# Softmax denominators of a gated attention layer, loaded in full and inverted in place instead of sent through memory a second time

## What was changed

SyncE takes the six loads of one side of the stacks first, then, behind one wait for the store, four loads of sums and denominators, then the six loads of the other side. All eight rows of each head's denominators are loaded, in the same form as the sums, and DVE inverts them where they lie, in two halves of 128 elements at places 10 and 11. The store of the reciprocals, its wait and the two loads that spread them are gone. GpSimd multiplies by the inverted tile. The statistics of the first layernorm, those of the second and the routing move to other places of the step, and GpSimd takes its power for the first layernorm earlier.

```diff
-        rdb = work[:, 6656:6912]
-        den = work[:, 6912:6976].rearrange("p (s i) -> p s i", s=2)
+        den = work[:, 6656:7168].rearrange("p (s l) -> p s l", s=2)
...
                 raw = att_raw[u].rearrange("b (h x) l -> x (b h) l", x=2 * DH)
-                sp.dma_start(den[:, r], raw[DH].rearrange("a (s i) -> a s i", s=DH)).then_inc(nd_in[r], 16)
                 for b in range(2):
+                    sp.dma_start(den[64 * b:64 * (b + 1), r], raw[DH:2 * DH, HEADS * b:HEADS * (b + 1)]).then_inc(nd_in[r], 16)
                     sp.dma_start(nat[64 * b:64 * (b + 1), r], raw[0:DH, HEADS * b:HEADS * (b + 1)]).then_inc(nd_in[r], 16)
-
-            def reciprocals_out(u):
-
-                sp.wait_ge(S["recip"], u + 1)
-                to = rden_dram[PAIRS * u:PAIRS * (u + 1)].rearrange("a (s i) -> (a s) i", s=DH)
-                sp.dma_start(to, den[:, u % 2]).then_inc(S["rd_out"], 16)
-
-            def reciprocals_in(u):
-
-                sp.wait_ge(S["rd_out"], 16 * (u + 1))
-                if u >= 1:
-                    sp.wait_ge(S["x1_ready"], u)
-                for b in range(2):
-                    src = rden_dram[PAIRS * u + HEADS * b:PAIRS * u + HEADS * (b + 1)].unsqueeze(0).to_broadcast([DH, HEADS, L])
-                    sp.dma_start(rdb[64 * b:64 * (b + 1)], src).then_inc(rdb_in, 16)
 
             def body(s):
                 t = 2 * s.half + s.odd
 
-                if s.on(3):
-                    sums_in(t - 3)
-                if s.on(3):
-                    reciprocals_out(t - 3)
                 if s.on(-1):
                     if t == -1:
                         sp.wait_ge(S["stacks_set"], 2)
                     stack_load(t + 1, 0)
                 if s.on(3):
-                    reciprocals_in(t - 3)
+                    sums_in(t - 3)
                 if s.on(-1):
                     stack_load(t + 1, 1)
...
                 if s.on(1):
                     max_parts(s.tile(1)[0])
+                if s.on(-2):
+                    u, uh, r = s.tile(-2)
+                    rstd(rs1, u, r, S["var1"], S["rstd1"])
                 if s.on(4):
                     u, uh, r = s.tile(4)
                     rstd(rs2, u, r, S["var2"], S["rstd2"])
...
-                    pool.wait_ge(nd_in[r], 48 * (uh + 1))
-                    pool.wait_ge(rdb_in, 32 * (u + 1))
+                    pool.wait_ge(nd_in[r], 64 * (uh + 1))
+                    pool.wait_ge(S["recip"], 2 * (u + 1))
                     link = chain(pool, S["x1_link"], 1, u)
-                    link(nc.gpsimd.tensor_tensor(nat[:, r], nat[:, r], rdb[:], ALU.mult))
+                    link(nc.gpsimd.tensor_tensor(nat[:, r], nat[:, r], den[:, r], ALU.mult))
...
-                    if s.on(3) and at == 4:
+                    if s.on(3) and at in (10, 11):
                         u, uh, r = s.tile(3)
-                        dve.wait_ge(nd_in[r], 48 * (uh + 1))
-                        nc.vector.reciprocal(den[:, r], den[:, r]).then_inc(S["recip"], 1)
+                        dve.wait_ge(nd_in[r], 64 * (uh + 1))
+                        mine = den[:, r, P * (at - 10):P * (at - 9)]
+                        nc.vector.reciprocal(mine, mine).then_inc(S["recip"], 1)
```

More of the change, by code:

```diff
@@ L67, in flamingo_gated_kernel @@
     att_raw = nc.dram_tensor("att_raw", [NT, 2, P, L], F32, kind="Internal").ap()
-    rden_dram = nc.dram_tensor("rden_dram", [NB * HEADS, L], F32, kind="Internal").ap()
     xd = nc.dram_tensor("xd", [ROWS, PW], F32, kind="Internal").ap()
@@ L185, in flamingo_gated_kernel @@
             x_T x_T_copied gu_ready act_T act_T_copied y_ready y_copied biased gate_ready sig_ready act_link
-            act_ready dest_ready wts_link wts_ready exp_w fin_ready rd_out zero_in x_in_next x_in_late setup_link sum_link""".split()
+            act_ready dest_ready wts_link wts_ready exp_w fin_ready zero_in x_in_next x_in_late setup_link sum_link""".split()
         S = {n: sem(n) for n in names}
@@ L191, in flamingo_gated_kernel @@
         o_out = sem("o_out")
-        rdb_in = sem("rdb_in")
         nd_in = [sem(f"nd_in{i}") for i in range(2)]
@@ L505, in body @@
                     scatter_rows(s, (1,))
-                if s.on(-2):
-                    u, uh, r = s.tile(-2)
-                    rstd(rs1, u, r, S["var1"], S["rstd1"])
                 if s.on(-2):
@@ L611, in body @@
                             nc.scalar.copy(osb[:], PV[:]).then_inc(S["o_copied"], 1)
-                        if at == 7 and s.on(4):
+                        if at == 11 and s.on(4):
                             u = s.tile(4)[0]
@@ L653, in route @@
                     done = 9 * u
-                    if at == 10:
+                    if at == 14:
                         dve.wait_ge(S["logits"], u + 1)
                         nc.vector.tensor_tensor(lg[:], RB[:, 0:E], br[:], ALU.add).then_inc(S["route_link"], 1)
-                    if at == 11:
+                    if at == 15:
                         dve.wait_ge(S["route_link"], done + 1)
                         nc.vector.max(best[:], lg[:]).then_inc(S["route_link"], 1)
-                    if at == 12:
+                u, uh, r = s.tile(5)
+                if s.on(5):
+                    done = 9 * u
+                    if at == 0:
                         dve.wait_ge(S["route_link"], done + 2)
@@ L663, in route @@
                         nc.vector.max_index(tidx[:], best[:], lg[:]).then_inc(S["route_link"], 1)
-                    if at == 13:
+                    if at == 1:
                         dve.wait_ge(S["route_link"], done + 3)
@@ L667, in route @@
                                                 ALU.is_equal).then_inc(S["route_link"], 1)
-                    if at == 14:
+                    if at == 2:
                         dve.wait_ge(S["route_link"], done + 4)
@@ L672, in route @@
                         nc.vector.tensor_tensor(tmp[:], hot[:], k_base, ALU.mult).then_inc(S["route_link"], 1)
-                    if at == 15:
+                    if at == 3:
                         dve.wait_ge(S["route_link"], done + 6)
@@ L676, in route @@
                         nc.vector.tensor_reduce(dst[:], tmp[:].rearrange("p k e -> p e k"), AX.X, ALU.add).then_inc(S["route_link"], 1)
[L677 to L681, removed]
+                    if at == 4:
+                        dve.wait_ge(S["route_link"], done + 7)
                         nc.vector.tensor_scalar(pay[:, r, H:PW].bitcast(U32), dst[:], tok_f[:, bass.ds(u, 1)], None, ALU.add)
-                    if at == 1:
+                    if at == 5:
                         dve.wait_ge(S["ranks"], u + 1)
                         nc.vector.tensor_tensor(slot_base[:], RB[:, E:2 * E], e_region, ALU.add).then_inc(S["route_link"], 1)
-                    if at == 2:
-                        dve.wait_ge(S["route_link"], done + 1)
+                    if at == 6:
+                        dve.wait_ge(S["route_link"], done + 8)
                         nc.vector.tensor_tensor(tmp[:], hot[:], slot_base[:].unsqueeze(1).to_broadcast([P, TOPK, E]),
                                                 ALU.mult).then_inc(S["route_link"], 1)
-                    if at == 3:
-                        dve.wait_ge(S["route_link"], done + 2)
+                    if at == 7:
+                        dve.wait_ge(S["route_link"], done + 9)
                         with nc.allow_low_precision("whole numbers under 2 ** 24"):
@@ L714, in body @@
                                                 AX.X, ALU.max).then_inc(S["max_ready"], 1)
-                    if s.on(4) and at == 0:
+                    if s.on(4) and at == 4:
                         u, uh, r = s.tile(4)
@@ L719, in body @@
                         nc.vector.bn_stats(st2[:], xs[:, u]).then_inc(S["stats2_link"], 1)
-                    if s.on(4) and at == 1:
+                    if s.on(4) and at == 5:
                         u, uh, r = s.tile(4)
@@ L723, in body @@
                         nc.vector.bn_aggr(mv2[:, r], st2[:]).then_inc(S["stats2"], 1)
-                    if s.on(-2) and at == 5:
+                    if s.on(-2) and at == 2:
                         u, uh, r = s.tile(-2)
@@ L732, in body @@
                         nc.vector.bn_stats(st1[:], xs[:, u]).then_inc(S["stats1_link"], 1)
-                    if s.on(-2) and at == 6:
+                    if s.on(-2) and at == 3:
                         u, uh, r = s.tile(-2)
@@ L736, in body @@
                         nc.vector.bn_aggr(mv1[:, r], st1[:]).then_inc(S["stats1"], 1)
-                    if s.on(4) and at == 2:
+                    if s.on(4) and at == 6:
                         u, uh, r = s.tile(4)
@@ L741, in body @@
                         nc.vector.tensor_scalar(rs2[:, r, 0:1], mv2[:, r, 1:2], EPS, None, ALU.add).then_inc(S["var2"], 1)
-                    if s.on(-2) and at == 7:
+                    if s.on(-2) and at == 5:
                         u, uh, r = s.tile(-2)
@@ L745, in body @@
```

(8 more changed lines are left out.)

## The program it belongs to

```python
def _L0_xattn_ref(q, k, v, gamma):          # k = v = ctx
    scale = 1.0 / jnp.sqrt(dq)              # 8 heads, dq = 8
    qk = jnp.einsum('bhdq,bhdl->bhql', qh, kh) * scale
    sm = jax.nn.softmax(qk, axis=-1)
    ret = jnp.einsum('bhql,bhdl->bhdq', sm, vh)
    return gamma * ret.reshape(B, Dv, Lq)
...
x = x + jnp.tanh(g_xattn[0]) * _L0_xattn_ref(_layernorm(x), ctx, ctx, gamma)
x = x + jnp.tanh(g_ffn[0]) * _L0_ffn_ref(_layernorm(x), ...)   # router, top 4 of 16, two matmuls per expert
```

## Where the time went without the edit

| | |
|---|---|
| time, median of 3 runs | 698.74 us (696.1 to 700.15) |
| profiled execution, its own time | 688.56 us |
| span of the profile | 686.7 us |
| PE busy / DVE busy / ACT busy / POOL busy | 531.9 / 457.7 / 271.6 / 241.6 us |
| mean granted TensorE clock | 0.805 |
| attention stage, first scores to last sums | about 45 to 370 us of the span |

### One profiled run, no edit

How to read it: one execution, slowest core, us unless ns; L and a number is a source line. 1 busy time by engine, 2 the same in 40 slices (tenths; PEclk the granted TensorE clock), 3 DMA queues, 4 the chain that set the end, 5 groups by cost and what they waited for, 6 DMA issues and landing times.

```text
span 686.7 us, 13237 instructions
## 1 busy us (share of the span) xinstructions
PE 531.9 (77%) x3188; PEld 240.7 (35%) x3189; DVE 457.7 (67%) x1275; ACT 271.6 (40%) x626; POOL 241.6 (35%) x331
## 2 busy tenths in 40 slices
PE   0677687777778787789885189999999999999700
PEld 0112122222222222222222136566665655666400
DVE  3767556666667666566423457887878777878668
ACT  2137445455455555455552023333333333333200
POOL 8222213455345443362433503323332323333300
PEclk9999657788566655665755589999999999999955
DMA  2686334454344453453534422232222222222089
GB/s 78 161 248 185 109 112 133 138 149 147 103 144 150 140 148 85 138 160 123 196 126 157 157 67 88 86 89 67 85 78 86 77 72 94 88 79 81 7 289 322
DMA packets 89244, 86.59 MB, mean 126 GB/s; under 512 B 15961, under 2 KB 79472, under 8 KB 89200
## 3 DMA queue, kind: packets, MB, share of 16 engines
q1 hardware_dynamic: 81248, 68.48, 33.8%
q0 software_dynamic: 6864, 17.32, 6.9%
q10 hardware_dynamic: 1088, 0.26, 0.2%
HBM read 46.94 MB, written 28.19 MB: 109 GB/s over the span
## 4 chain that ended last, share of the span: by engine, by line
PE 45%; DMA 19%; SPq 17%; DVE 10%; issue 5%; ACT 2%; POOL 2%; DVEq 0%; ACTq 0%; POOLq 0%
PE bank L999 18%; SPq L300 10%; PE bank L1018 9%; DMA att_raw<-area 9%; PE bank L880 6%; DMA work<-att_raw 5%; PE bank L890 5%; DVE xs L853 3%; DVE mx L713 3%; PE bank L1009 2%; PE bank L1028 2%; SPq L342 2%; SPq L327 1%; DMA yd<-work,idxc 1%; PE bank L967 1%
## 5 line engine op out<-in xcount | busy, mean ns | idle before, releaser
L713 DVE TENSOR_REDUCE mx<-bank 128x2 f32<-128x512 f32 x256 | 172.6, 682 | 65.0 <-PE bank L897 63.2
L562 ACT ACTIVATE work<-bank 128x512 f32<-128x512 f32 x256 | 151.7, 600 | 149.8 <-PE bank L890 144.3
L890 PE MATMUL bank<-area 64*128 64x256 bf16 x512 | 125.2, 352 | 65.1 <-DVE mx L713 42.6
L999 PE MATMUL bank<-wgu,work 128*128 x316 | 149.1, 594 | 2.4 <-ACT work L629 1.6
L537 POOL DMA_INDIRECT yd<-work,idxc x79 | 77.4, 979 | 180.3 <-DVE work L836 174.3
L897 PE MATMUL bank<-area 62*128 62x256 bf16 x512 | 128.7, 356 | 9.6 <-DMA area<-work 6.2
L880 PE MATMUL bank<-work 128*32 128x256 f32 x1024 | 118.4, 549 | 0.7 <-ACT work L562 0.7
L890 PEld LDWEIGHTS bank<-area 64*128 64x128 bf16 x512 | 35.3, 104 | 180.5 <-ACT work L562 103.1
L1018 PE MATMUL bank<-wdn,work 128*128 x316 | 83.1, 386 | 1.8 <-ACT work L641 1.6
L484 POOL DMA_INDIRECT xd<-pay,slots x64 | 64.7, 1011 | 19.0 <-issue 12.9
L826 DVE TENSOR_TENSOR work<-bank,area 128x512 f32<-128x512 f32 x79 | 54.7, 692 | 21.6 <-PE bank L999 15.0
(11 more groups left out here) (135 smaller groups left out, 560.5 us busy)
## 6 DMA issues: line engine op xcount, KB each, us to landing
area<-work SPq DMA_DIRECT2D x192, 64.0 KB, 2.0
work<-xd SPq DMA_DIRECT2D x79, 136.0 KB, 2.1
wgu<-in_L_ffn_gate_up_proj SPq DMA_DIRECT2D x16, 512.0 KB, 4.1
area<-yd SPq DMA_DIRECT2D x16, 512.0 KB, 8.3
wdn<-in_L_ffn_down_proj SPq DMA_DIRECT2D x16, 256.0 KB, 4.5
att_raw<-area SPq DMA_DIRECT2D x16, 256.0 KB, 4.5
area<-_L_ffn_gate_up_proj_bias SPq DMA_DIRECT2D x8, 512.0 KB, 5.9
xd<-zpay SPq DMA_DIRECT2D x4, 544.0 KB, 5.8
```

Source lines behind the costliest of these rows:

```text
L562: nc.scalar.activation(prob[:, n % HEADS], ST[n % 2][:], ACT.Exp, scale=SCALE).then_inc(S["exp_ready"], 1)
L713: nc.vector.tensor_reduce(mx[:, t % 2, to:to + 2], S1[at % 2][:].rearrange("p (c l) -> p c l", c=2), AX.X, ALU.max).then_inc(S["max_ready" ...
L890: return nc.tensor.matmul(ST[n % 2][:, c * L:(c + 1) * L], stk[lo:lo + 64, u % 4, 1, h, c * P:(c + 1) * P], stk[lo:lo + 64, u % 4, 0, h], ...
L999: ins = nc.tensor.matmul(GU[slot % 2][:], xT[:, slot % 2, c * P:(c + 1) * P], wgu[:, e, c], start=(c == 0), stop=(c == HC - 1))
```

## Forecast, written ahead of the run

The prediction took SyncE's queue order to set the attention stage's pace, with PE limiting the gain. Steps were to give 14 to 18 us, with the tail about 17: 698.7 - 17 = 682 us, range 665 to 699.

## Timing with the edit

The kernel now needs 8.0% less time.

The changed kernel took 638.85 us (median of 4 runs, 632.55 to 644.75) against 697.42 us (4 runs, 687.55 to 700.15). The ratio is 0.920, 95% interval 0.901 to 0.940: 8% faster, 58.6 us by the medians. The ratio leaves out runs more than 1.5% above the fastest of their kernel, so it differs a little from the 0.916 of the medians. The profiled executions lie 51.5 us apart, 688.56 and 637.03 us.

The account below looks back on a forecast made before the run.

Parts of the forecast that it names:

- SyncE's order sets the pace, and its round would lose about 8 us: Attention stage: SyncE's queue, 20.3 us from store to store, sets the pace; losing about 8 us puts it under PE's step.
- most of VectorE's 44.7 us of waiting ahead of the reciprocals would go: Attention steps: reciprocals at the eleventh and twelfth place come long after their data, so most of 44.7 us of stalls goes.
- the reciprocal's size: VectorE in attention: 6.3 ns an element, 0.96 us for 128, twice a tile; 1.6 us more a tile, 25 us over 16.
- The rival by which these reciprocals would hold the maxima and give 708 us: Attention: two 1 us reciprocals hold maxima PE waits for, adding 1.6 us a tile with nothing given back; slower given 0.18.
- the term for the steps: Attention steps: with PE idle 2.5 us in 20, 1 to 1.3 us of each of 14 steps goes, 14 to 18 us.
- the tail, 2 us won: Attention's tail: the trip goes, 1.40 + 2.59 us and two issues, against longer reciprocals; about 2 us won.

## Afterwards

### Why the prediction was right about the direction and wrong about the size

**The main cause.** In the kernel before, a step of the attention stage was a loop that closed through memory, in two ways of nearly the same length, which share the way from the store to the reciprocal. One ran through VectorE: store the raw sums, load the denominators, invert them at place 4 of the step, do the rest of the step, copy the sums, store. In one step of its profile that was 9.5 us to the reciprocal and 11.8 us to the copy, 21.9 us from store to store. The other was SyncE's own queue, which issued or waited without rest, 20.3 us in another step. Behind the reciprocal the chain that ended last took SyncE's way in eight steps and VectorE's in four, 12 us by either. The change opens both. The reciprocals sit at places 10 and 11, behind their data, and SyncE is done 12.6 us after the store. The step fell from 20.55 to 16.93 us, 54.2 us over fifteen steps, and a tail longer by 3.1 us makes it 51.1 of the 51.5 us between the profiled executions. Closing a loop again in the changed kernel takes the gain back, in whole or in part: with the two reciprocals moved forward to places 4 and 5 it took 710.27 us instead of 638.85, and with SyncE loading the sums first and waiting for them 662.83 us.

**What each part is worth.** Built up one part at a time, as ratios to the kernel before:

| kernel | ratio | step, us |
|---|---|---|
| before | 1.000 | 20.55 |
| full denominators and no second trip, routing at its new places; SyncE waits for the loads, reciprocals at places 4 and 5 | 0.980 (0.974 to 0.987) | 19.9 |
| and the reciprocals at places 10 and 11 | 0.956 (0.951 to 0.962) | 18.8 |
| and SyncE no longer waits for the loads | 0.932 (0.926 to 0.938) | 17.6 |
| and six stack loads ahead of the wait for the store (the whole change) | 0.920 (0.901 to 0.940) | 16.9 |

Each step figure is from one profiled execution. The last row isn't clear of noise: its interval touches that of the row above. A step's length from one profile is good to about 0.6 us (the changed kernel with its reciprocals narrowed to one element had the same time and a step of 17.5 us). The parts depend on each other. With the new order of SyncE and the reciprocals put back to places 4 and 5, nothing else, the kernel took 710.27 us, 1.6% slower than before: the new order delays the sums (9.4 us behind the store against 6.95 us with the sums loaded first), which costs next to nothing at place 10 and the whole gain at place 4. With the reciprocal left out of the old kernel, so that VectorE is never held and SyncE waits for the load alone, only 2.2% was won, because SyncE's round took over: PE's waits for its stacks rose from 12.2 to 49.7 us in a stretch of 200 us. With SyncE's queue freed of the reciprocal in the changed kernel's places, but the small reciprocal at place 4 and the trip kept, 3.4% was won.

**Right in part: SyncE's order sets the pace, and its round would lose about 8 us.** Its work from store to last issue is 12.6 us instead of 20.3. But it was one of two loops, and the prediction named VectorE's wait for the denominators only as idle time that PE passes on in part.

**Right: most of VectorE's 44.7 us of waiting ahead of the reciprocals would go.** 16.0 us are left, 3.2 us of them between 100 and 300 us of the span.

**Right: the reciprocal's size; too high: the fear of it.** The estimate of 0.96 us was measured as 0.94 us. The rival by which these reciprocals would hold the maxima and give 708 us did not come. Nor does its sum come out: 1.6 us in each of 16 tiles on top of 698.7 us would be 724 us. With the reciprocals narrowed to one element the kernel took 638.45 us, the same as the changed kernel, so the 25 us of added work cost nothing where it stands.

**Wrong: the term for the steps, 1 to 1.3 us in each of 14, 14 to 18 us in all.** It was 3.6 us in each of 15, 54.2 us. I sized it by what PE idles at an unchanged clock (2.5 us in 20) instead of by the length of the loop. PE's idle time per step fell by only 0.8 us, from 4.3 to 3.5. The other 2.8 us are PE's busy time, 16.3 to 13.5 us a step, as the granted clock over the fifteen steps rose from 0.67 to 0.84. Busy time at 1.2 GHz (0.57, the clock of the stretch that the prediction read, means mostly that level) was counted as work that can't shrink. A higher clock alone isn't enough: with the reciprocal left out of the old kernel it was 0.79 from 100 to 300 us and the step still 19.7 us, as SyncE's loop was closed. Nor are the two separate: the part of VectorE's loop behind the reciprocal holds PE's own products, so a low clock lengthens that loop (eight score products took 1.01 us in it, and 0.57 us in the changed kernel at the full clock). How much of the gain is the opened loops and how much the clock that came with them was not tried.

**Wrong: the tail, 2 us won.** By the two profiles it lost 3.1 us. The last store took 6.25 us to land where it had taken 3.39, and the load behind it 4.53 us instead of 2.55. That eats the trip that was saved there. What delayed them was not tried, and the tail varies: 27.8 us with the reciprocals narrowed, where 34.9 us stand in the changed kernel.

**What the second trip itself cost.** With the small reciprocal at place 9, behind its data, keeping the trip gave 673.87 us with the sums loaded ahead of all stack loads and 659.76 us with them between the two sides; without the trip those orders gave 648.96 and 638.85 us. So the trip was worth about 3.7 points in the first order and 2.5 in the second (0.945, 0.939 to 0.950, against 0.920, 0.901 to 0.940). In the first it puts a store and two loads more, less one load of denominators, into SyncE's queue, which then has no rest (without the trip it rests 30.9 us in 200). In the second SyncE rests 25.4 us in 200, and the chain runs through the trip, GpSimd's work and the parts of the maxima that PE needs: the landing of the spread reciprocals is 23 us of it over the fifteen steps.

**Open.** How the first 2.0% of the table split between the trip and the moved places of the routing was not tried. Nor was why a kernel with the reciprocal at place 4 mostly has a low clock.

### What to carry to other kernels

Where a step's result goes out and comes back in the next step, write down the whole loop: store, landing, loads, the engine's place that waits, and all that this engine must still do before the next store can go. The gain of opening it is the loop's length less that of the next longest path, not the idle time of the busiest engine; and busy TensorE time at the lower clock can shrink with it. Look for a second loop of about the same length first, since freeing one alone wins little, and a new order that delays data is only free once its consumer stands later.

### What the runs showed of the hardware

- The same 256 KB store landed in 2.7 us (median) when SyncE had rested ahead of it, and in 5.8 us when it was issued right behind two weight loads of 512 and 256 KB, in the kernel with the small reciprocal at place 9, the trip kept and the sums loaded first. In the seven kernels in which SyncE rested more than 20 us in 200 ahead of the store the medians were 2.5 to 3.6 us, in the four in which it had next to no rest there 4.5 to 5.8 us. So here a queue without rest had the longer waits of its own. The Trainium skill, DMA: Bandwidth & Descriptors, "Queues, rings and completion order", says that SyncE's transfers use one row of rings and that each DMA engine takes the descriptors of a ring in order; the two medians agree with that.
- VectorE's reciprocal took 152, 353 and 937 ns for 1, 32 and 128 elements of each partition, about 6.2 ns an element.
- The granted clock from 100 to 300 us was 0.68, 0.71 and 0.74 in three of the four kernels with a reciprocal at place 4 (the kernel before; the changed kernel with its reciprocals moved forward; the same with SyncE waiting for the sums as well) and 0.79 in the fourth, in which SyncE was freed and the trip kept. In the others it was 0.76 to 0.83. With the reciprocal left out of the old kernel PE waited in one piece of about 5 us a step and had 0.79; before, it waited in many short pieces for the maxima (28.3 us in 34 waits) and had 0.68. The Trainium skill, TensorE: Matmul & The Clock Gate, "Part 1: The HAM clock gate", says that the clock is low by default and that activity releases it. Here PE with more busy time had the lower clock (155.60 against 133.78 us in 200), but a low clock also lengthens busy time, so these rows neither bear the rule out nor refute it.
